# Expert rows transposed by DMA, row totals taken on ScalarE, two scaled maxima at once

### What is the reference?

```python
x = x + tanh(g_xattn[0]) * L0_xattn(layernorm(x), ctx)      # 16 heads of 16
x = x + tanh(g_ffn[0])   * L0_ffn(layernorm(x))             # experts
x = x + tanh(g_xattn[1]) * L1_xattn(layernorm(x), ctx)      # 16 heads of 64
x = x + tanh(g_ffn[1])   * L1_ffn(layernorm(x))             # low rank

# attention (both layers): each row's softmax over the 77 keys
scores = einsum('bqhd,bkhd->bhqk', q * SCALE, k)
attn = softmax(scores, axis=-1)
# experts: probabilities of the two best, renormalised
h = gelu(einsum('bsd,edf->bsef', x, W1) + b1, approximate=False)
y = einsum('bsef,efd->bsed', h, W2) + b2
```

### Which lines change?

In the experts, SyncE issues two DMA transposes for each tile (128 rows each, SBUF to SBUF) in place of TensorE's eight transposes and VectorE's copy. The transposed rows now have two buffers; GpSimd gathers the next tile when both transposes of this one have landed, and SyncE issues the transposes of tile i + 1 once the up products of tile i - 1 are done, ahead of the write of tile i - 1. In the second attention each of the 16 exponentials of a step also accumulates its row's total (`accum_out`), and VectorE's sum over the 77 keys of all heads is left out there; the reciprocal moves up to where the sum was. In both attentions the scaled maxima of the first two banks are computed by one VectorE instruction, not by two.

```diff
+        xgT_odd = sb("xgT_odd", [P, 2, C, TT], F16)
...
-                    def scaled_maximum(t, par, b):
-                        heads = slice(HEADS_UP_TO[b], HEADS_UP_TO[b + 1])
-                        dve.wait_ge(max_done, 3 * t + (b + 1))
+                    def scaled_maxima(t, par, b0, b1):
+                        heads = slice(HEADS_UP_TO[b0], HEADS_UP_TO[b1])
+                        dve.wait_ge(max_done, 3 * t + b1)
                         nc.vector.tensor_scalar(nmax[:, par, heads], smax[:, par, heads], -softmax_scale, None,
-                                                ALU.mult).then_inc(nmax_done, 1)
+                                                ALU.mult).then_inc(nmax_done, b1 - b0)
...
-                            for b in range(2):
-                                scaled_maximum(s + 1, odd, b)
-                        if ok(s):
+                            scaled_maxima(s + 1, odd, 0, 2)
+                        if ok(s) and layer != 0:
+                            dve.wait_ge(exp_done, H * (s + 1))
+                            wait(dve, nrm_done, s - 1)
+                            nc.vector.reciprocal(srec[:, par, :], ssum[:, par, :]).then_inc(rec_done, 1)
+                        if ok(s) and layer == 0:
                             dve.wait_ge(exp_done, H * (s + 1))
                             nc.vector.tensor_reduce(ssum[:, par, :], S[:, par, 0:HK].rearrange("p (h k) -> p h k", k=SK),
                                                     AX, ALU.add).then_inc(sum_done, 1)
...
                                                     ALU.subtract, ALU.mult).then_inc(xn_done, 1)
                         if combine and ok(s + 5):
                             add_expert(s + 5, odd, pair + 2 + par, 1)
-                        if ok(s):
+                        if ok(s) and layer == 0:
                             dve.wait_ge(sum_done, s + 1)
                             wait(dve, nrm_done, s - 1)
                             nc.vector.reciprocal(srec[:, par, :], ssum[:, par, :]).then_inc(rec_done, 1)
                         if ok(s + 1):
-                            scaled_maximum(s + 1, odd, 2)
+                            scaled_maxima(s + 1, odd, 2, 3)
...
+                                sums = {} if layer == 0 else {"accum_out": ssum[:, par, h:h + 1]}
                                 nc.scalar.activation(S[:, par, h * SK:(h + 1) * SK], pS[:, b, at:at + SK], ACT.Exp,
-                                                     bias=nmax[:, par, h:h + 1], scale=softmax_scale).then_inc(exp_done, 1)
+                                                     bias=nmax[:, par, h:h + 1], scale=softmax_scale, **sums).then_inc(exp_done, 1)
...
-        xgT = view(work, m_o + 512, [2, C, TT], F16)
+        xgT = [view(work, m_o + 512, [2, C, TT], F16), xgT_odd]
...
-                    for i in range(E - AHEAD):
-                        write(i)
-                    sp.wait_ge(s_wlv, N2 - W2_BEFORE)
-                    for i in range(KV_EARLY):
-                        write(E - AHEAD + i)
-                        wkv1_load(sp, i)
-                    with sp.Fori(E - AHEAD + KV_EARLY, NT) as i:
-                        write(i)
+                    def transpose(i):
+                        wait(sp, s_up, 4 * (i - 1))
+                        for s in range(2):
+                            sp.wait_ge(s_xg[s], 16 * (i + 1))
+                            sp.dma_start(xgT[i % 2][:, :, :, s * P:(s + 1) * P].rearrange("p a c n -> p (a c) n"), xg[:, s, :],
+                                         transpose=True).then_inc(s_xt[i % 2][s], 16)
+
+                    transpose(0)
+                    for i in range(NT):
+                        if i + 1 < NT:
+                            transpose(i + 1)
+                        if i > 0:
+                            write(i - 1)
+                        if i == E - AHEAD:
+                            sp.wait_ge(s_wlv, N2 - W2_BEFORE)
+                        if E - AHEAD <= i < E - AHEAD + KV_EARLY:
+                            wkv1_load(sp, i - (E - AHEAD))
+                    write(NT - 1)
...
-                    def step(i, par, h):
-                        wait(pool, s_gt2, i)
+                    def step(i, par):
+                        for s in range(2):
+                            wait(pool, s_xt[1 - par][s], 16 * ((i + 1) // 2))
                         pool.wait_ge(s_gi, i + 1)
-                        index(i + 1, 1 - par)
+                        if i + 1 < NT:
+                            index(i + 1, 1 - par)
                         for s in range(2):
                             nc.gpsimd.indirect_dma_start(xg[:, s, :], None, xs, bass.IndirectOffsetOnAxis(
                                 ap=idx_ring[:, par, s:s + 1], axis=0)).then_inc(s_xg[s], 16)
                     index(0, 0)
-                    pairs(pool, NT + 1, step)
-                    for s in range(2):
-                        pool.wait_ge(s_xg[s], 16 * (NT + 1))
+                    for i in range(NT):
+                        step(i, i % 2)
...
-                    def transposes(i):
-                        wait(pe, s_gx, i)
-                        for s in range(2):
-                            pe.wait_ge(s_xg[s], 16 * (i + 1))
-                            for part in range(2):
-                                for c in range(C):
-                                    last = nc.tensor.transpose(pXg[:, part, c, s * P:(s + 1) * P],
-                                                               xg[:, s, part * D + c * P:part * D + (c + 1) * P], ident16[:])
-                        last.then_inc(s_gt2, 1)
-
-                    def up(i, e, b):
+                    def up(i, par, e, b):
...
-                                        xgT[:, px, c, :], start=(n == 0), stop=(n == 3 * C - 1))
+                                        xgT[par][:, px, c, :], start=(n == 0), stop=(n == 3 * C - 1))
...
-                        pe.wait_ge(s_gx, i + 1)
-                        up(i, e, 0)
+                        for s in range(2):
+                            pe.wait_ge(s_xt[par][s], 16 * h + 16)
+                        up(i, par, e, 0)
                         if before is not None:
                             down(before, e_before, 3)
-                        up(i, e, 1)
-                        up(i, e, 2)
+                        up(i, par, e, 1)
+                        up(i, par, e, 2)
                         down(i, e, 0)
-                        up(i, e, 3)
-                        transposes(i + 1)
+                        up(i, par, e, 3)
...
-                    def rows(i):
-                        dve.wait_ge(s_gt2, i + 1)
-                        nc.vector.tensor_copy(xgT.rearrange("p s c n -> p (s c n)"),
-                                              pXg.rearrange("p s c n -> p (s c n)")).then_inc(s_gx, 1)
...
-                        rows(i + 1)
...
-                    rows(0)
+                    dve.wait_ge(s_gw, 4)
```

More of the change, by code:

```diff
@@ L1196, in flamingo_kernel @@
         s_xg = [sem("moe_rows_0"), sem("moe_rows_1")]
-        s_gt2 = sem("moe_transposed")
-        s_gx = sem("moe_transpose_copied")
+        s_xt = [[sem(f"moe_transposed_{par}_{s}") for s in range(2)] for par in range(2)]
         s_up = sem("moe_up")
@@ L1205, in flamingo_kernel @@
         s_yw = sem("moe_out_written")
-        pXg = banks[:, 5, :].bitcast(F16).rearrange("p (s c n) -> p s c n", s=2, c=C)
         pY = banks[:, 4, :].rearrange("p (s d) -> p s d", s=2)
@@ L1294, in expert, with tile @@
                         return pe.value_load(tile_expert[0:1, bass.ds(i, 1)], min_val=0, max_val=E - 1)
-                    def tile(i, before=None, e_before=None):
+                    def tile(i, par, h, before=None, e_before=None):
                         if before is not None:
@@ L1300, in tile @@
                         e = expert(i)
-                        pe.wait_ge(s_gx, i + 1)
-                        up(i, e, 0)
+                        for s in range(2):
+                            pe.wait_ge(s_xt[par][s], 16 * h + 16)
+                        up(i, par, e, 0)
                         if before is not None:
                             down(before, e_before, 3)
-                        up(i, e, 1)
-                        up(i, e, 2)
+                        up(i, par, e, 1)
+                        up(i, par, e, 2)
                         down(i, e, 0)
-                        up(i, e, 3)
-                        transposes(i + 1)
+                        up(i, par, e, 3)
                         down(i, e, 1)
                         return e
-                    transposes(0)
-                    e = tile(0)
+                    e = tile(0, 0, 0)
                     for i in range(1, E + 1):
-                        e = tile(i, i - 1, e)
+                        e = tile(i, i % 2, i // 2, i - 1, e)
                     with pe.Fori(E // 2, (NT - 1) // 2) as i:
```

(4 more changed lines are left out.)

### What did one profiled run look like?

One profiled execution on the slowest core, in us unless ns is written; L12 is line 12 of the kernel. 1 busy time (PEld: TensorE's weight loads), 2 busy tenths in 40 slices (PEclk: granted clock), 3 DMA queues, 4 the chain that ended last, 5 costly groups with the idle time before them and its releaser, 6 DMA issues. The chain is left out here.

```text
span 1259.5 us, 29277 instructions
## 1 busy us (share of the span) xinstructions
PE 1150.1 (91%) x8956; PEld 916.8 (73%) x8957; DVE 918.6 (73%) x1857; ACT 656.0 (52%) x1791; POOL 548.5 (44%) x641
## 2 busy tenths in 40 slices
PE   5699999968689999999999999987999999977897
PEld 4478888845379988888888888774677777754443
DVE  4799999967757655555555553465999999967997
ACT  2499999925234333232232332344666666645775
POOL 4677777655032211122222112045999999720100
PEclk9799999979689999999999999997999999989999
DMA  5250000045221221111111123130111111000112
GB/s 173 77 175 18 1 1 1 1 147 177 85 71 50 66 81 50 50 50 42 50 50 49 44 49 86 52 72 25 35 35 34 34 34 35 9 1 1 34 34 67
DMA packets 51190, 67.51 MB, mean 54 GB/s; under 512 B 6708, under 2 KB 41648, under 8 KB 50993
## 3 DMA queue, kind: packets, MB, share of 16 engines
q1 hardware_dynamic: 44209, 47.69, 11.6%
q0 software_dynamic: 6912, 18.88, 5.5%
HBM read 47.95 MB, written 18.61 MB: 53 GB/s over the span
## 5 line engine op out<-in xcount | busy, mean ns | idle before, releaser
L1334 ACT ACTIVATE work<-banks,b_cols 128x256 f32<-128x256 f32 x312 | 131.0, 471 | 287.7 <-PE banks L1266 287.7
L573 ACT ACTIVATE work<-banks,nmax 128x77 f32<-128x77 f32 x1024 | 228.9, 388 | 0.2
L1266 PE MATMUL banks<-work,region_a 128*128 128x256 f16 x1872 | 224.8, 274 | 0.9 <-DVE work L1348 0.9
L692 PE MATMUL banks<-region_b,work 128*128 128x256 f16 x1920 | 222.5, 274 | 3.3 <-DVE x_res L512 3.3
L1285 PE MATMUL banks<-region_b,work 128*128 x1872 | 223.3, 273 | 0.0
L692 PEld LDWEIGHTS banks<-region_b,work 128*128 128x128 f16 x1920 | 189.0, 99 | 26.4 <-DVE work L500 2.9
L1266 PEld LDWEIGHTS banks<-work,region_a 128*128 x1872 | 183.2, 98 | 23.7 <-issue 1.2
L1285 PEld LDWEIGHTS banks<-region_b,work 128*128 128x128 f16 x1872 | 181.5, 98 | 20.3
L1355 DVE CAST work<-work 128x512 f16<-128x512 f32 x156 | 66.2, 424 | 140.1 <-ACT work L1334 140.1
L626 POOL TENSOR_TENSOR work<-work,srec 128x1232 f32<-128x1232 f32 x64 | 143.8, 2246 | 42.1 <-DVE srec L546 42.1
L1232 POOL COPY idx_ring<-slot_token 128x2 int32 (+1 forms) x41 | 7.5, 183 | 339.3 <-PE banks L1255 302.0
(11 more groups left out here) (227 smaller groups left out, 1693.6 us busy)
## 6 DMA issues: line engine op xcount, KB each, us to landing
ys<-work SPq DMA_DIRECT2D x39, 256.0 KB, 2.2
region_a<-in_L_ffn_W SPq DMA_DIRECT2D x31, 256.0 KB, 2.8
region_b<-in_L_ffn_W SPq DMA_DIRECT2D x7, 1024.0 KB, 7.4
x_res<-in_x SPq DMA_DIRECT2D x4, 1024.0 KB, 11.3
xs<-region_b SPq DMA_DIRECT2D x8, 512.0 KB, 3.5
out<-x_res SPq DMA_DIRECT2D x8, 512.0 KB, 2.9
wkv_early<-in_L_xattn_w_kv SPq DMA_DIRECT2D x6, 256.0 KB, 3.2
work<-xs,idx_ring POOLq DMA_INDIRECT x80, 2.8
```

The costliest lines, as they stand in the source:

```text
L573: nc.scalar.activation(S[:, par, h * SK:(h + 1) * SK], pS[:, b, at:at + SK], ACT.Exp, bias=nmax[:, par, h:h + 1], scale=softmax_scale).the ...
L692: last = nc.tensor.matmul(pO, PT[:, par, pp, j, :], VW[:, pv, b2, j, :], start=(n == 0), stop=(n == 3 * J - 1))
L1266: last = nc.tensor.matmul(banks[:, b, (f % 2) * TT:(f % 2) * TT + TT], wA[:, bass.ds(e, 1), o:o + P].rearrange("p a m -> p (a m)"), xgT[:, ...
L1334: nc.scalar.activation(hf[:, b % 2, k * TT:(k + 1) * TT], banks[:, b, k * TT:(k + 1) * TT], ACT.Gelu, bias=b1f[:, bass.ds(e * FC + (2 * b ...
```

### How long did it take before?

| | us |
|---|---|
| median of 3 runs | 1263.99 (1261.31 to 1264.37) |
| the profiled execution, its own time | 1261.27 |
| its span in the trace | 1259.5 |
| PE (TensorE) busy | 1150.1 (91%) |
| DVE (VectorE) busy | 918.6 (73%) |
| ACT (ScalarE) busy | 656.0 (52%) |
| POOL (GpSimd) busy | 548.5 (44%) |

### Faster or slower?

Faster: a run takes 1.2% less time than it did.

The changed kernel takes 1247.14 us (median of 4 runs, 1244.24 to 1247.59), the kernel before 1262.95 us in the same comparison: a ratio of 0.9883, 95% interval 0.9856 to 0.9909. By that ratio it is about 15 us faster; between the medians lie 15.8 us. In the traces the span falls from 1259.5 to 1242.5 us, 17.0 us.

The account below looks back on a forecast made before the run. TensorE was taken to bound the experts, with TensorE and GpSimd nearly full beside VectorE in the second attention. Sum: 1264 - 13 (experts) - 5 (second attention) + 4 (later exponentials) = 1250 us, range 1236 to 1284.

Parts of the forecast that it names:

- The experts' saving: Experts: TensorE sets the pace; without eight transposes (0.44 of 10.92 us a tile) 39 tiles save 17 us, counted as 15.
- The DMA path: Experts: one turn of gather, transpose, next gather takes 9 to 10 us and hides under the remaining 10.5, near the limit.
- The prediction's 6 us for the gathers: Experts: 3.3 us from the transposes' end to the second gather's issue end, plus 2.8 us landing, together about 6 us.
- The first tile: Start of the experts: the first tile's transpose is exposed and costs 2 us of the saving.
- In the second attention little came out: Second attention: 1.43 us a step leaves VectorE, but about 0.15 us comes out, 5 us over 32 steps.
- The term for later exponentials: Second attention, ScalarE: each accumulating exponential grows by about 0.1 us; later exponentials cost 4 us in all.
- the way to a slower kernel: Second attention: accumulations add 0.25 us or more, ScalarE exceeds 9 us a step, about 35 us lost: 1286 us; slower 0.31.
- The joint maximum: Attention: the joint scaled maximum saves one short VectorE instruction a step, 1 us.
- The experts' 13 us: Experts: net saving in the sum, 15 us less 2 for the first tile's exposed transpose.
- 1 us net: Second attention: 5 us saved over 32 steps less 4 us for later exponentials.

### Why was the prediction right?

**The experts' saving was read rightly.** The prediction read from the trace that TensorE sets the pace in the experts, that one tile takes 10.92 us, and that the eight transposes hold 0.44 us of it; 39 tiles would save 17 us, of which it counted 15, as the DMA path looked near its limit. Measured were tiles of 10.48 us (from the ninth on, every second one up to 0.15 us longer) and 16.4 us less from the first up product to the last down product, 15.3 us less with the experts' part alone. This is the main cause of the measured outcome: with the experts' part alone the kernel took 1250.22 us against 1263.0 us, and with eight unused transposes put back on TensorE it took 1263.62 us, all else of the change in place. So it was TensorE's own time that was saved, and neither VectorE's copy of 0.69 us a tile nor the waits between engines that went with the transposes.

**The DMA path keeps up, as forecast, at the low end of 9 to 10 us.** The prediction put one turn of gather, transpose and next gather there, under the 10.5 us that a tile takes. In the changed kernel's trace the index copy is at 471.96, the second gather is issued at 473.89 and lands 3.2 us later (the median), 5.1 us after the copy; both transposes then need 3.8 us, from their issue at 478.73 to the next index copy at 482.57. Together that is 9.0 us. The rest of the tile's 10.5 us passes while the transposes wait for the up products that still read their buffer. The prediction's 6 us for the gathers were too many: the time to landing runs from the start of an issue (the second of the two transposes is issued at about 480.0 and has landed by 482.57), and it was added to the end of one, so 0.94 us were counted twice. The Trainium skill, "Advanced Engine Details and Errata", X-Bar Transpose (TRN2), says that transposing DMAs are as fast as plain ones. No run here compares equal sizes: a transpose of 128 KB lands in 2.5 us, and the write of a tile's 256 KB, a plain DMA, in 2.3 us.

**The first tile cost what was forecast.** The prediction counted 2 us for the first transpose, which nothing hides. From the start of the first transposes to the first up product the changed kernel takes 4.1 us and the kernel before 2.0 us, 2.1 us more; the three other kernels with DMA transposes take 4.1 us too. The whole start of the stage grew by 3.6 us in this pair of traces, since the first rows were also gathered later, 6.53 us after the stage's first instruction in place of 5.08 us. That is not the transposes' cost: in the four kernels with DMA transposes the first of them starts 4.7 to 6.8 us after that instruction.

**In the second attention little came out, as forecast, but fewer steps gave it.** The prediction said that of the 1.43 us a step taken from VectorE only about 0.15 us would come out, since TensorE and GpSimd are nearly full too. Steps, from one tile's addition to the residual to the next, fell from 7.975 to 7.834 us, 0.14 us. Counted over 32 steps this was to be 5 us; from the first addition to the 23rd it is 3.1 us, and over the nine steps behind them nothing more (76.8 us before, 76.9 us in the changed kernel). With the attention's part alone the kernel took 1260.15 us against 1263.0 us, about 3 us less. The whole stage, first score to last product, is only 1.3 us shorter in the changed kernel's trace, as the part ahead of its first residual addition takes 34.1 us there and 32.5 us before. Over the six traces that part lies between 30.2 and 34.8 us, and why it varies stays open.

**The term for later exponentials was set too high.** The prediction guessed 0.1 us for each accumulation on ScalarE and charged 4 us for exponentials that come later. One accumulation measured 0.077 us, well under the 0.18 us at which ScalarE would have become the limit, so the way to a slower kernel, with ScalarE taking over 9 us a step, was not taken: ScalarE is busy 97.93 of 120 us there. The charge does not show in the steps: with no totals made at all in the second attention they were no shorter (7.859 us). That kernel took 1244.44 us (1242.79 to 1249.57) against 1247.14 us (1244.24 to 1247.59), ranges that overlap, so a cost of up to some 3 us outside the steps is neither shown nor excluded. In those steps TensorE is busy 159.81 of 160 us with totals and 159.55 us without.

**The joint maximum gave nothing** where 1 us was forecast: in the first attention the steps take 6.012 us before and 6.022 us in the changed kernel.

The sum came out 3 us above the measured time (1250 against 1247.14 us). The experts' 13 us (15 less 2) met 12.8 us with their part alone. The second attention was to give 1 us net (5 less 4) and gave about 3 us: its two terms were both too large and partly cancelled, which is luck. The remaining 1 us is the start of the sum: it began at 1264 us, and the kernel before took 1262.95 us. The trace of the changed kernel also shows 2.9 us less in the stage between experts and second attention; with the experts' part alone that stage took as long as before (81.7 against 81.3 us), so it is not counted as the change's.

### What carries over to other kernels?

Where TensorE had no gap over a whole stage (140.00 of 140 us busy), a slot of 0.45 us moved elsewhere came back in full in most tiles. The path that took the work turned round in 9.0 us, faster than a tile, and was buffered so that it waited for its consumer and not the other way round. Where three engines were nearly full at once, relieving one gave only what the next one left: 1.43 us off VectorE gave 0.14 us a step. To learn whether it is an engine's time or its waits that were saved, put the work back with its results unused, and look for the old tile time.

### What did the runs show of the hardware?

A ScalarE activation that accumulates leaves a second instruction in the trace, the reading of the accumulator; with 77 columns a row the pair repeats every 0.30 us, where the activation alone repeats every 0.22 us.

A DMA transpose of 128 rows of 512 float16 values, SBUF to SBUF, lands 2.5 us after its issue, and the two of a tile keep SyncE for 2.50 us (478.73 above). The page of the changed kernel, its packets and its DMA issues (count, us to landing):

```profile
DMA packets 93529, 77.50 MB, mean 62 GB/s; under 512 B 49108, under 2 KB 84048, under 8 KB 93329
...
ys<-work SPq DMA_DIRECT2D x39, 256.0 KB, 2.3
...
work<-xs,idx_ring POOLq DMA_INDIRECT x78, 3.2
...
work<-work SPq DMA_TRANSPOSE x40, 2.5
xgT_odd<-work SPq DMA_TRANSPOSE x38, 2.5
```

They move in small pieces: the packets under 512 bytes rise from 6708 before to 49108, about 544 for each of the 78 transposes. The gathers of the experts land in 3.2 us, 2.8 us before.

VectorE's scaled maximum lasted between 103 and 1531 ns in the changed kernel, for 12 or 4 values a row. The timeline of the second attention shows what stood beside a long one:

```profile
943.63 0.72 POOL L638 TENSOR_TENSOR x_res<-x_res,b_row 128x256 f32 x1
...
944.13 0.93 DVE L485 TENSOR_SCALAR nmax<-smax 128x12 f32<-128x12 f32 x1
...
944.32 0.71 POOL L641 TENSOR_TENSOR work<-work,region_b 128x256 f32<-128x256 f32 x1
```

It starts at 944.13, under GpSimd's first operation, and ends at 945.06, just after GpSimd's second operation, which ends at 945.03 (944.32 and 0.71). The Trainium skill, "SBUF — State Buffer", Who interferes with whom, says that VectorE's tensor_scalar has modes that use the port pair which it shares with GpSimd, and that the engine which comes second waits for the other's whole instruction. The trace is consistent with that; no run here took GpSimd's operation away, or shows in which mode the maximum ran.
